# Degrees from contiguous mask columns turned over by one identity product, rows through DRAM in natural order a step ahead, halves at both ends

### Which function is being tuned?

```python
h = jnp.maximum(_layernorm(x, axis=-1), 0.0)          # x: (16, 512, 128) float32
masks = jnp.stack([(adj == 1) & (adj != 1), adj == 1])  # adj: (16, 512, 512) int32
deg = jnp.maximum(masks.sum(axis=2), 1.0)[..., None]
def conv(x, w_rel, w_root, b):
    out = jnp.einsum('bnd,de->bne', x, w_root) + b
    for r in range(2):
        agg = jnp.einsum('bij,bid->bjd', masks[r], x) / deg[r]
        out = out + jnp.einsum('bjd,de->bje', agg, w_rel[r])
    return out
h = jax.nn.elu(conv(h, w_rel1, w_root1, b1))
h = jax.nn.elu(conv(h, w_rel2, w_root2, b2))
return x + h
```

### Which lines change?

- The degree products read 128 neighbouring mask columns instead of every fourth one. The clamped degrees (128 x 4) are transposed by one product with the identity to 4 x 128, inverted there, and stored to DRAM as four contiguous rows. The store and the load of the row are issued at another place of the DMA queue's order.
- Adjacency loads and mask semaphores work in halves; the masks get a fifth buffer.
- Before its first work TensorE transposes the identity 28 times. Batch 0 is normalised, rounded and aggregated in halves.
- In the last batch, layer 2 runs in two column halves from the aggregation to the store, the second half in PSUM banks of layer 1; VectorE takes over the `_lo` part of its aggregate from GpSimd.
- All five lists are put in another order, with the steps at both ends written out.

```diff
-    ADJ, MASKS, TWO = 3, 4, 2
+    ADJ, MASKS, TWO = 3, 5, 2
...
             def save_rdeg(b):
                 sp.wait_ge(rdeg_done, b + 1)
-                sp.dma_start(rdeg_all[b].rearrange("(q c) -> q c", c=K), rdeg[b % TWO][:]
+                sp.dma_start(rdeg_all[b].rearrange("(c q) -> c q", q=P), rdegT[b % TWO][:]
                              ).then_inc(rdeg_saved[b % TWO], 16)
...
             def step(s):                          # SyncE
-                (save_rdeg(s), store(s - 4), spread_rdeg(s), load_adj(s + 3), load_x(s + 6))
+                load_adj(s, 1)
+                save_rdeg(s - 1)
+                load_adj(s + 2, 0)
+                load_x(s + 3)
+                spread_rdeg(s - 1)
+                store(s - 6)
...
+            def raise_clock():                    # TensorE
+                pe.wait_ge(constants_set, 1)
+                for i in range(28):
+                    nc.tensor.transpose(deg_ps[:, i % K * P:(i % K + 1) * P], ident[:], ident[:])
+
+            def aggregate_first_hi(half):
...
             def sum_degrees(b):
...
-                halves = mask[b % MASKS][:].bitcast(BF16).rearrange("p k (q c t) -> p k c q t", c=K, t=2)
+                halves = mask[b % MASKS][:].bitcast(BF16).rearrange("p k (j t) -> p k j t", t=2)
                 for c in range(K):
                     for k in range(K):
-                        mm = nc.tensor.matmul(deg_ps[:, c:c + 1], halves[:, k, c, :, 1], ones[:],
+                        mm = nc.tensor.matmul(deg_ps[:, c:c + 1], halves[:, k, c * P:(c + 1) * P, 1], ones[:],
                                               start=(k == 0), stop=(k == K - 1))
                 mm.then_inc(deg_summed, 1)
+
+            def transpose_degree(b):
+                pe.wait_ge(deg_done, b + 1)
+                nc.tensor.transpose(deg_ps[0:K, P:2 * P], deg[b % TWO][:], ident[:]).then_inc(deg_transposed, 1)
...
             def step(s):                          # TensorE, s now counts from the newest batch
+                sum_degrees(s)
+                transpose_h0(s)
+                aggregate_lo(0, s - 1, h0_lo, h0_lo_done)
+                root_hi(1, s - 3, minus_h1T_hi, h1T_hi_done)
+                transpose_degree(s)
+                transpose_h2(s - 4)
+                transpose_h1(s - 2)
+                root_lo(1, s - 3, minus_h1T_lo, h1T_lo_done)
+                root_hi(0, s - 1, h0T_hi, h0T_hi_done)
+                rel_hi(1, s - 3)
+                aggregate_hi(1, s - 2, minus_h1_hi, h1_hi_done)
+                rel_lo(1, s - 3)
+                rel_hi(0, s - 1)
+                root_lo(0, s - 1, h0T_lo, h0T_lo_done)
+                aggregate_lo(1, s - 2, minus_h1_lo, h1_lo_done)
+                rel_lo(0, s - 1)
+                aggregate_hi(0, s, h0_hi, h0_hi_done)
...
+            raise_clock()
             sum_degrees(0)
             transpose_h0(0)
+            aggregate_first_hi(0)
+            spread_first_rdeg(0)
+            aggregate_first_hi(1)
             multiply_empty_relation(0)
...
+            aggregate_hi(1, LAST, minus_h1_hi, h1_hi_done, 0)
+            aggregate_lo(1, LAST, minus_h1_lo, h1_lo_done, 0)
+            aggregate_hi(1, LAST, minus_h1_hi, h1_hi_done, 1)
+            aggregate_lo(1, LAST, minus_h1_lo, h1_lo_done, 1)
...
+            rel_lo(1, LAST, 0)
+            rel_hi(1, LAST, 1)
+            transpose_h2(14)
+            rel_lo(1, LAST, 1)
+            transpose_h2(LAST, 0)
+            transpose_h2(LAST, 1)
...
             def step(s):                          # VectorE
+                mean_and_variance(s)
+                divide_by_degree(1, s - 5)
+                minus_elu(1, s - 6, minus_h2T)
+                clamp_degree(s - 2)
+                minus_elu(0, s - 4, minus_h1T)
+                statistics(s + 1)
+                invert_degree(s - 2)
+                divide_by_degree(0, s - 3)
+                make_mask(s - 1, 0)
+                rest_h1(s - 4)
+                add_x(s - 6)
+                rest_h0T(s - 2)
+                make_mask(s - 1, 1)
...
+            def rest_last_n(half):                # VectorE, nT - nT_hi of the last batch
...
             def invert_degree(b):
+                if b < PROMPT: ...
+                else:
+                    dve.wait_ge(deg_transposed, b - PROMPT + 1)
+                    wait(dve, rdeg_saved[b % TWO], 16 * transfers(b - TWO, TWO))
+                    nc.vector.reciprocal(rdegT[b % TWO][:], deg_ps[0:K, P:2 * P]).then_inc(rdeg_done, 1)
```

More of the change, by code:

```diff
@@ L32, in graph_block_kernel, with columns, blocks, upto @@
     rdeg_all = nc.dram_tensor("rdeg_all", [BATCHES, N], F32).ap()
+    LAST = BATCHES - 1
     def has(b):
         return 0 <= b < BATCHES
+    def columns(half):
+        return slice(0, N) if half is None else slice(half * N // 2, (half + 1) * N // 2)
+    def blocks(half):
+        return slice(0, K) if half is None else slice(half * K // 2, (half + 1) * K // 2)
+    def upto(b, half):
+        return b + 1 if half is None else b + 1 + half
     with ExitStack() as ctx:
@@ L100, in graph_block_kernel @@
         x_loaded = [sem(f"x_loaded{i}") for i in range(BATCHES)]
-        adj_loaded = [sem(f"adj_loaded{i}") for i in range(ADJ)]
+        adj_loaded = [[sem(f"adj_loaded{i}_{half}") for half in range(2)] for i in range(ADJ)]
         out_stored = [sem(f"out_stored{i}") for i in range(TWO)]
@@ L214, in _ @@
             load_x(4)
+            load_adj(4, 0)
             load_x(5)
-            for s in range(BATCHES + 4):
-                step(s)
+            load_adj(3, 1)
+            save_rdeg(2)
+            load_adj(5, 0)
+            load_x(6)
+            spread_rdeg(2)
+            load_adj(4, 1)
+            save_rdeg(3)
+            load_adj(6, 0)
+            load_x(7)
+            spread_rdeg(3)
+            load_adj(5, 1)
+            save_rdeg(4)
+            load_adj(7, 0)
+            load_x(8)
@@ new lines, in _ @@
+            spread_rdeg(4)
+            load_adj(6, 1)
+            store(0)
+            save_rdeg(5)
+            load_adj(8, 0)
+            load_x(9)
+            spread_rdeg(5)
+            for s in range(7, 11):
+                step(s)
+            load_x(14)
+            load_adj(11, 1)
+            save_rdeg(10)
+            load_x(15)
+            load_adj(13, 0)
+            spread_rdeg(10)
+            store(5)
+            load_adj(12, 1)
+            load_adj(14, 0)
+            save_rdeg(11)
@@ new lines, in _ @@
+            spread_rdeg(11)
+            store(6)
+            load_adj(13, 1)
+            load_adj(14, 1)
+            save_rdeg(12)
+            load_adj(15, 0)
+            spread_rdeg(12)
+            store(7)
+            save_rdeg(13)
+            load_adj(15, 1)
+            spread_rdeg(13)
+            store(8)
+            store(9)
+            save_rdeg(14)
+            spread_rdeg(14)
+            save_rdeg(15)
+            store(10)
+            spread_rdeg(15)
+            store(11)
@@ L218, in _ @@
+            store(12)
+            store(13)
+            store(14)
+            store(LAST, 0)
+            store(LAST, 1)
             for i in range(TWO):
-                sp.wait_ge(out_stored[i], 16 * BATCHES // TWO)
+                sp.wait_ge(out_stored[i], 16 * (BATCHES // TWO + (i == LAST % TWO)))
         @block.tensor
@@ L229, in multiply_empty_relation @@
                                  start=True, stop=True).then_inc(empty_relation_done, 1)
-            def aggregate_hi(layer, b, h_hi, h_hi_done):
-                wait(pe, n_done[layer], b)
+            def raise_clock():
[3 more added lines that the diff above has]
+            def aggregate_first_hi(half):
+                if half == 0:
+                    pe.wait_ge(h0_hi_half_done, 1)
+                    pe.wait_ge(mask_done, 1)
+                else:
+                    pe.wait_ge(h0_hi_done, 1)
+                    pe.wait_ge(mask_done, 2)
+                for k in range(half * K // 2, (half + 1) * K // 2):
+                    nc.tensor.matmul(agg_ps[0][:], h0_hi[0][:, k, :], mask[0][:, k, :], start=(k == 0), stop=False)
@@ L233, in aggregate_hi @@
+            def aggregate_hi(layer, b, h_hi, h_hi_done, half=None):
+                bank = agg_ps[0] if half == 1 else agg_ps[layer]
+                if half == 1:
+                    pe.wait_ge(n_done[0], b + 1)
+                else:
+                    wait(pe, n_done[layer], b)
                 pe.wait_ge(h_hi_done, b + 1)
-                pe.wait_ge(mask_done, b + 1)
+                pe.wait_ge(mask_done, 2 * (b + 1))
+                c = columns(half)
                 for k in range(K):
-                    nc.tensor.matmul(agg_ps[layer][:], h_hi[b % TWO][:, k, :], mask[b % MASKS][:, k, :],
+                    nc.tensor.matmul(bank[:, c], h_hi[b % TWO][:, k, :], mask[b % MASKS][:, k, c],
@@ L257, in root_hi @@
-            def root_hi(layer, b, hT_hi, hT_hi_done):
+            def root_hi(layer, b, hT_hi, hT_hi_done, half=None):
                 if b == 0:
```

(220 more changed lines are left out.)

370 lines of the change are left out of this document (195 added, 175 removed).

### What does the profiler show before the change?

One profiled execution on the slowest core, in us unless ns is written; L12 is line 12 of the kernel. 1 busy time (PEld: TensorE's weight loads), 2 busy tenths in 40 slices (PEclk: granted clock), 3 DMA queues, 4 the chain that ended last, 5 costly groups with the idle time before them and its releaser, 6 DMA issues.

```text
span 166.7 us, 3144 instructions
## 1 busy us (share of the span) xinstructions
PE 148.7 (89%) x908; PEld 120.9 (73%) x908; DVE 115.6 (69%) x307; ACT 122.5 (73%) x230; POOL 116.9 (70%) x141
## 2 busy tenths in 40 slices
PE   0089989999999999899999999999999999998931
PEld 0087867878888868688888888888887879875610
DVE  1366849969678779587877778797978675655631
ACT  3346968798878879587978788797978784876530
POOL 2371996997979777696979797979797937465320
PEclk9999999999999999999999999999999999999985
DMA  4999992949877487959596979564866060402222
GB/s 162 290 339 351 351 349 51 310 68 238 181 178 255 110 273 107 324 114 272 151 244 191 188 238 191 176 187 155 148 237 125 1 128 1 109 23 63 63 63 63
DMA packets 30513, 29.46 MB, mean 177 GB/s; under 512 B 3360, under 2 KB 20512, under 8 KB 30496
## 3 DMA queue, kind: packets, MB, share of 16 engines
q1 hardware_dynamic: 30496, 29.26, 64.1%
HBM read 25.04 MB, written 4.22 MB: 176 GB/s over the span
## 4 chain that ended last, share of the span: by engine, by line
PE 75%; DMA 11%; issue 4%; DVE 3%; POOL 3%; ACT 2%; POOLq 1%; SPq 0%; DVEq 0%; ACTq 0%
PE agg_ps_l L236 16%; PE agg_ps_l L242 15%; PE v_ps_l L249 15%; PE deg_ps L284 9%; PE v_ps_l L254 8%; PE h0T_ps L300 4%; DMA adj_in<-in_adj_dram 4%; PE minus_h_ps L314 4%; DMA rdeg_all<-rdeg 3%; PE minus_h_ps L307 3%; DMA rdeg_row<-rdeg_all 3%; POOL minus_h1T_lo L698 2%; POOL nT_lo_l L704 1%; PE deg_ps L291 1%; ACT expT_l L437 1%
## 5 line engine op out<-in xcount | busy, mean ns | idle before, releaser
L704 POOL TENSOR_TENSOR nT_lo_l<-nT_l,nT_hi_l 128x512 fp32r<-128x512 f32 x32 | 45.4, 1417 | 27.8 <-ACT nT_hi_l L428 26.7
L406 ACT ACTIVATE h<-x_all,shift,rstd 128x128 f32<-128x128 f32 x64 | 26.3, 484 | 5.4 <-POOL shift L686 5.4
L527 DVE TENSOR_TENSOR nT_l<-agg_ps_l,rdeg_row 128x512 f32<-128x512 f32 x32 | 22.0, 688 | 11.1 <-DMA rdeg_row<-rdeg_all 8.8
L437 ACT ACTIVATE expT_l<-v_ps_l,bias 128x512 f32<-128x512 f32 x32 | 22.0, 686 | 7.9 <-PE v_ps_l L254 7.7
L428 ACT ACTIVATE nT_hi_l<-nT_l 128x512 fp32r<-128x512 f32 x32 | 20.2, 630 | 8.5 <-DVE nT_l L527 8.4
L284 PEld LDWEIGHTS deg_ps<-ones,mask 128*128 128x128 bf16 x256 | 16.8, 167 | 12.9 <-DVE mask L540 9.4
L284 PE MATMUL deg_ps<-ones,mask 128*128 128x1 bf16 x256 | 18.1, 200 | 8.8 <-DVE mask L540 8.8
L540 DVE TENSOR_SCALAR mask<-adj_in 128x1024 fp32r<-128x1024 int32 x32 | 23.0, 725 | 2.7 <-DMA adj_in<-in_adj_dram 2.6
L569 DVE SCALAR_TENSOR_TENSOR minus_h2T<-v_ps_l,bias,expT_l 128x512 f32<-128x512 f32 x16 | 12.0, 751 | 17.3 <-ACT expT_l L443 17.3
L692 POOL TENSOR_TENSOR h_lo<-h,h_hi 128x512 fp32r<-128x512 f32 x16 | 20.7, 1291 | 2.4 <-ACT h_hi L413 2.4
L698 POOL TENSOR_TENSOR minus_h1T_lo<-minus_h1T,minus_h1T_hi 128x512 fp32r<-128x512 f32 x16 | 20.7, 1296 | 2.0 <-ACT minus_h1T_hi L423 1.4
(11 more groups left out here) (60 smaller groups left out, 284.5 us busy)
## 6 DMA issues: line engine op xcount, KB each, us to landing
adj_in<-in_adj_dram SPq DMA_DIRECT2D x16, 1024.0 KB, 7.6
x_all<-in_x_dram SPq DMA_DIRECT2D x16, 256.0 KB, 7.7
out_dram<-out_sb SPq DMA_DIRECT2D x16, 256.0 KB, 2.6
rdeg_row<-rdeg_all SPq DMA_DIRECT2D x14, 256.0 KB, 5.0
weights<-in_L_gnn_w_rel_dram SPq DMA_DIRECT2D x2, 128.0 KB, 6.5
rdeg_all<-rdeg SPq DMA_DIRECT2D x14, 2.0 KB, 4.3
weights<-in_L_gnn_w_root_dram SPq DMA_DIRECT2D x2, 64.0 KB, 6.2
bias_in<-in_L_gnn_b_dram SPq DMA_DIRECT2D x2, 0.5 KB, 5.9
```

Of the source, the lines that this page charges most:

```text
L406: a = nc.scalar.activation(h0[b % TWO][:, k, :], x_block(b, k), ACT.Relu, bias=shift[b % TWO][:, k:k + 1], scale=rstd[b % TWO][:, k:k + 1])
L437: nc.scalar.activation(expT[layer][:], v_ps[layer][:], ACT.Exp, bias=bias[:, layer:layer + 1], scale=(1.0, -1.0)[layer]).then_inc(exp_done ...
L527: nc.vector.tensor_tensor(nT[layer][b % TWO][:], agg_ps[layer][:], rdeg_row[b % MASKS][:], ALU.mult).then_inc(n_done[layer], 1)
L704: nc.gpsimd.tensor_tensor(nT_lo[layer][b % TWO][:], nT[layer][b % TWO][:], nT_hi[layer][b % TWO][:].bitcast(F32), ALU.subtract).then_inc(n ...
```

### How fast was the old version?

| what | value |
|---|---|
| time, median of 3 (lowest to highest) | 167.23 us (166.89 to 168.27) |
| the profiled execution: its time / its span | 168.52 us / 166.7 us |
| busy, share of the span: PE, ACT, POOL, DVE | 89%, 73%, 70%, 69% |
| PE busy in 120 to 140 us / 150 to 160 us / 160 to 167 us | 20.00 / 8.44 / 1.12 us |
| granted TensorE clock, 0 to 160 us / 160 to 167 us | 1.00 / 0.58 |
| chain that ended last: PE / DMA / issue | 75% / 11% / 4% |
| longest wait of PE in total: for DVE's first mask (line 540) | 8.8 us, once |
| all other waits of PE, summed | 5.8 us |
| VectorE's wait for the degree row from DRAM (line 527) | 8.8 us |
| median time to landing: degrees out, 2 KB / row in, 256 KB | 4.3 us / 5.0 us |

### What was expected?

The prediction took TensorE to set the pace, with the gain at the ends: 167.2 + 1.6 - 1.0 - 2.1 - 0.5 - 3.5 - 0.8 = 160.9 us, range 157.5 to 165.

### Did it help?

New time over old: 0.941, so faster.

| | before | after |
|---|---|---|
| time, median (lowest to highest) | 167.75 us (166.89 to 169.69) | 157.53 us (156.98 to 158.25) |
| span of the profiled execution | 166.7 us | 155.1 us |
| ratio of the times | | 0.941, 95% interval 0.934 to 0.948 |
| busy: PE / ACT / POOL / DVE | 89 / 73 / 70 / 69% | 94 / 79 / 74 / 82% |
| VectorE's wait for the row from DRAM | 8.8 us | none in the trace |

The account below looks back on a forecast made before the run.

Parts of the forecast that it names:

- TensorE sets the pace between the ends: Between about 40 and 148 us TensorE is busy nearly without a gap, 8.84 us a step, 16 steps 141.4 us.
- Neighbouring columns leave the degree products as they are, bound by their weight loads: In TensorE's steps, contiguous mask columns leave the 16 degree products unchanged, so no time is gained there.
- The new transpose costs 0.12 us in each of 14 batches: In TensorE's steps, one added transpose a batch for 14 batches, about 0.12 us each: +1.6 us.
- The earlier row hardly reaches TensorE, 1 us: VectorE's 8.8 us of waiting for the row hardly reach TensorE; of TensorE's 5.8 us of waits, 1 us goes.
- Work at full pace at the start, -2.1 us: At the start, 28 identity transposes run in idle time, so work of 9 to 15 us goes at full pace.
- First mask ready earlier, -0.5 us: At the start, where TensorE stands for 8.82 us, the first mask ready a little earlier gives -0.5 us.
- Better end, halves and VectorE's rest, -4.3 us: Last batch: overlapping halves, rest on VectorE and better filled end, about 3.5 us; last addition and store in halves, 0.8 us.
- The new order could hold TensorE 0.6 us a step, by the degree transpose or a late row: Way to a slower kernel: TensorE held 0.6 us in each of 14 steps, 169 us; slower by over 1% had chance 0.06.

### Why was the prediction right on the direction and wrong on the cause?

The forecast was 160.9 us, with a range of 157.5 to 165; the kernel took 157.5 us. The forecast gain of 6.3 us was measured as 10.2 us, and it came from another place than forecast.

**The main cause is the weight load of the degree products.** TensorE sums the degrees in 256 products of 128 mask columns with a vector of ones. Each loads 128 columns as weights and streams a single column, and the products start as closely as their loads. With columns 16 bytes apart one load starts every 60 ns; with neighbouring columns, 4 bytes apart, every 25 ns. A batch's sixteen fall from 0.99 to 0.42 us, a run's by some 9 us. With every fourth column put back into the new kernel its step went from 8.39 to 8.97 us, its span from 155.1 to 164.1 us and its time to 166.2 us (157.5 and 159.0 us with neighbouring columns).

**It needs the earlier row to count.** Neighbouring columns alone in the old kernel gave 170.8 us beside 170.9 us: nothing. In that run the reciprocals went out to DRAM (5.6 us) and came back as a row (5.3 us), and this closed a chain of 18.8 us over two steps; nine middle steps took 81.8 us, as in the old kernel (81.4 us). A wait of 3.06 us for the mask of batch 2 ate up what the products saved outside these steps. With the same transfers but a scaling that did not wait for them, the nine steps of the old order took 75.8 us and the kernel 161.8 us, 0.964 of the old kernel in place of 0.996. In the new kernel, where the row arrives in time, they take 75.9 us. SyncE's transfers in one of its steps:

```profile
87.87 0.27 SPq L203 DMA_DIRECT2D rdeg_all<-rdegT  x1
88.19 0.37 SPq L180 DMA_DIRECT2D x_all<-in_x_dram  x1
88.60 0.51 SPq L185 DMA_DIRECT2D adj_in<-in_adj_dram  x1
89.22 0.40 SPq L209 DMA_DIRECT2D rdeg_row<-rdeg_all  x1
```

The load of the row, which waits for the store to land, is issued 1.35 us after it, and most of that time SyncE spends on issuing the two loads between them. The median over the 14 batches is 1.3 us; in the old kernel it was 4.3 us. Which of the two changes did that, the four rows of 512 bytes in place of 128 pieces of 16 bytes or the place in the queue's order, was not tried apart.

Point by point:

- *TensorE sets the pace between the ends.* Right: between 40 and 140 us it is busy 19.2 to 20.0 us of every 20 before the change and at least 19.96 us after it, and 0.57 us more in its products made each step of the new kernel 0.58 us longer.
- *Neighbouring columns leave the degree products as they are, bound by their weight loads.* This is the step that failed. They are bound by their weight loads, and just for that reason the layout of the columns sets their time. The forecast took the old load time as the engine's own, with no row that had the other layout. The term was 0 and measures about -9.0 us (16 x 0.57). The Trainium skill, in "SBUF — State Buffer", section "Door 1: The DMA port swizzle", says that SBUF is read in lines of 16 bytes and that each step to a new line costs extra, so that four float32 is as far as one can stride for free, given two or more reads per line. The runs agree on the line: 62 ns at 16 as at 32 bytes. They differ on "free": two reads per line take 35 ns against 25 ns with four, a step of four float32 takes 62 ns, and the measurement decides.
- *The new transpose costs 0.12 us in each of 14 batches.* Right: 0.11 us, +1.5 us.
- *The earlier row hardly reaches TensorE, 1 us.* For the old step length about right: nine middle steps exceeded 9 x 8.84 us by 1.8 us before, and 9 x 8.39 us by 0.4 us after, 1.4 us better. But the point of the row was missed: with it late, the cheaper products left nine steps as long as they were (81.8 against 81.4 us).
- *Work at full pace at the start, -2.1 us.* Mis-sized: the pace doubled as said (four transposes in 0.63 in place of 1.09 us). But without the 28 identity transposes batch 3 was reached 18.56 us after the first degree product, with them after 18.83 and 18.40 us, and to the end of the span they are worth 0.3 to 0.7 us. The forecast took busy time for path; the path there runs through the second mask and the weights. The old kernel's granted clock of 1.00 over its first microseconds, in the table before the change, is no reading either: its trace has no clock record before 14.4 us.
- *First mask ready earlier, -0.5 us.* The first degree product began at 7.72 in place of 8.82 us, but at 9.08 us in another execution of the same kernel; it varies more than the term.
- *Better end, halves and VectorE's rest, -4.3 us.* Mis-sized. With layer 2 of the last batch whole again the kernel took 160.8 beside 159.0 us: the halves are worth 1.8 us, 2.3 us in the traces. The balance below leaves 1.6 us for the whole end, so the rest of it, VectorE's part and the other order, brought nothing that shows. The "slow" last transposes of the old kernel (1.12 us) ran at a granted clock of 0.50 after 2.23 us of idle time; with halves the idle time was 1.06 us, the clock 1.00 and the transposes took 0.93 us.
- *The new order could hold TensorE 0.6 us a step, by the degree transpose or a late row.* It did not: neither wait is in the trace.

Balance of the two spans: degree products -9.0, degree transposes +1.5, late rows -1.4, first degree product earlier -1.1, end -1.6, together -11.6 us, measured 155.1 - 166.7 = -11.6 us. The end is worked out: the time behind batch 13's first degree product fell from 46.97 to 45.64 us; in it the new order does 1.63 us of work that the old one did earlier (seven products) and three degree transposes (0.3 us), and saves 1.7 us on three sums. The -1.1 us is of these two executions alone, as said above. In the forecast the terms for the start and the end were too large and the largest term was missing. That the time still came out at the lower edge of the range, 157.53 us against 157.5 us, is these errors partly cancelling: luck, not the mechanism.

### What carries over to other kernels?

When products are as short as their weight loads, look at how far apart the loaded columns lie: neighbouring columns of a float32 mask (read as bf16 halves) loaded more than twice as fast here as every fourth one, at the same size and count. Before trusting a saving on the busiest engine, find the next loop behind it (here a round trip through DRAM, visible before the change as 8.8 us of waiting on VectorE, which did not limit the kernel) and shorten it in the same change. Take a term for slow or cold work from the distance between two landmarks, not from the busy time of the operations in between.

### What did the runs show of the hardware?

- Products that stream one column against bf16 weights of 128 columns by 128 rows start every 25 ns with weight columns 4 bytes apart, 35 ns at 8, 62 ns at 16 and 62 ns at 32 bytes.
- VectorE's reciprocal of the same 512 degrees took 0.18 us as 128 x 4 before and 0.94 us as 4 x 128 after: it is the elements per partition that cost. That added 0.76 us a batch to VectorE, and no wait of TensorE in the trace is for it.
- From the issue of the store of 2 KB to the issue of the load that waits for it, median of 14: 1.3 us with four rows of 512 bytes, 4.3 us with 128 pieces of 16 bytes. The place in the queue's order changed too, and the two were not tried apart.
- TensorE's clock after idle time: in the old order with neighbouring columns TensorE waited 3.06 us for a mask, and the granted clock was 0.50, its lower level, from 19.4 to 26.2 us; four aggregating products that take 1.10 us elsewhere took 1.91 us there.
